# Row sums and two edge cells of a fused graph layer, placed elsewhere in the order of work

**Profiler page.** The page is one execution under the profiler, slowest core; times in us unless marked ns, Lnnn a source line. Parts: engine busy times, 40 slices in busy tenths (PEclk is TensorE's granted clock), DMA queues, the critical chain, the costliest instruction groups (busy, mean ns, idle before and its releaser), DMA issues.

```text
span 441.6 us, 3772 instructions
## 1 busy us (share of the span) xinstructions
PE 401.5 (91%) x1285; PEld 179.0 (41%) x1285; DVE 261.9 (59%) x468; ACT 270.7 (61%) x312; POOL 28.5 (6%) x32
## 2 busy tenths in 40 slices
PE   2999999999985996999999799998999999999980
PEld 2733334544331432444334354343544444444440
DVE  0544440154399768797799957899745664043084
ACT  1375653037877999999999868878665541210134
POOL 1000001000000004000005000022000002001011
PEclk9999999699986998999999999999999999999996
DMA  7979889904505751575202950222022448341003
GB/s 268 357 288 304 324 301 394 388 11 145 240 7 190 256 214 73 190 266 186 95 2 98 400 214 27 95 96 95 0 79 89 165 187 319 125 179 72 0 1 95
DMA packets 22063, 75.46 MB, mean 171 GB/s; under 512 B 2547, under 2 KB 6536, under 8 KB 15764
## 3 DMA queue, kind: packets, MB, share of 16 engines
q1 hardware_dynamic: 21276, 74.76, 46.1%
q10 hardware_dynamic: 760, 0.38, 0.3%
HBM read 74.06 MB, written 1.07 MB: 170 GB/s over the span
## 4 chain that ended last, share of the span: by engine, by line
PE 62%; ACT 17%; DVE 14%; issue 3%; DMA 2%; SPq 0%; ACTq 0%; DVEq 0%
PE ps L1618 16%; PE ps L1663 12%; PE ps L1498 10%; ACT arena L711 8%; ACT arena L704 5%; DVE arena L1205 4%; PE ps L1522 4%; DVE arena L1191 2%; PE ps L1589 2%; ACT arena L676 2%; PE ps L1634 2%; PE ps L1632 2%; PE ps L1638 2%; PE ps L1488 2%; DMA xT<-in_xT 2%
## 5 line engine op out<-in xcount | busy, mean ns | idle before, releaser
L1618 PE MATMUL ps<-arena,x_nat 128*128 128x512 f32 x384 | 178.9, 613 | 10.3 <-DVE arena L1205 8.5
L1205 DVE TENSOR_TENSOR arena<-arena,ring 128x1536 f32<-128x1536 f32 x64 | 112.5, 1758 | 12.4 <-ACT arena L711 12.1
L1618 PEld LDWEIGHTS ps<-arena,x_nat 128*128 128x128 f32 x384 | 72.8, 195 | 102.4 <-issue 85.8
L711 ACT ACTIVATE arena<-arena,top_bias 128x1536 f32<-128x1536 f32 x64 | 100.7, 1574 | 13.2 <-DVE arena L1191 10.5
L704 ACT ACTIVATE arena<-arena,depth_col 128x512 f32<-128x512 f32 x88 | 60.3, 712 | 15.4 <-PE ps L1618 14.9
L1191 DVE TENSOR_SCALAR arena<-arena,depth_col 128x512 f32<-128x512 f32 x104 | 47.7, 492 | 35.2 <-PE ps L1618 33.4
L1663 PE MATMUL ps<-ring,supT 128*128 128x512 f32 x128 | 58.4, 594 | 0.0
L1498 PE MATMUL ps<-ring,x_nat 128*128 128x512 f32 x96 | 47.2, 629 | 0.0
L630 ACT ACTIVATE arena<-ring 128x2048 fp8e4<-128x2048 f32 x16 | 30.4, 1910 | 25.7 <-DVE ring L975 22.7
L1663 PEld LDWEIGHTS ps<-ring,supT 128*128 128x128 f32 x128 | 23.8, 190 | 27.5 <-issue 27.3
L978 DVE TENSOR_SCALAR arena<-ring 128x2048 bf16<-128x2048 f32 x16 | 19.6, 1227 | 19.2 <-PE ps L1508 19.1
(11 more groups left out here) (138 smaller groups left out, 308.2 us busy)
## 6 DMA issues: line engine op xcount, KB each, us to landing
ring<-in_adjT SPq DMA_DIRECT2D x48, 1024.0 KB, 5.1
ring<-in_adj SPq DMA_DIRECT2D x16, 1024.0 KB, 6.7
arena<-rden_rows SPq DMA_DIRECT2D x4, 768.0 KB, 4.0
xT<-in_xT SPq DMA_DIRECT2D x1, 1024.0 KB, 6.7
out<-arena SPq DMA_DIRECT2D x4, 256.0 KB, 2.3
arena<-in_gat_WT SPq DMA_DIRECT2D x1, 192.0 KB, 2.3
arena<-in_level_sel ACTq DMA_DIRECT2D x1, 192.0 KB
wih<-in_edge_WihT SPq DMA_DIRECT2D x1, 192.0 KB, 4.8
```

The lines of the kernel that those rows point to most:

```text
L711: nc.scalar.activation(weights[:, b % ESLOT, :, :], weights[:, b % ESLOT, :, :], ACT.Exp, bias=top_bias[:, 0:1], scale=-1.0).then_inc(S["e ...
L1205: V.tensor_tensor(weights[:, e, :, :], weights[:, e, :, :], adj_block.unsqueeze(1).broadcast_to([P, HEADS, BANK]), ALU.mult).then_inc(S["w ...
L1618: last = mm(ps[:, acc_bank(c, h), :], x_nat[:, j, :], weights[:, j % ESLOT, h, :], start=j == 0, stop=j == NB - 1, skip_group_check=True)
```

**Timings so far.**

- median of 3 runs: 441.6 us
- the profiled execution's own time: 443.43 us
- its span in the trace: 441.6 us
- PE busy: 401.5 us (91%)
- ACT busy: 270.7 us (61%)
- DVE busy: 261.9 us (59%)
- products of the bodies, L1618: 178.9 us
- exponentials, L711: 64 of 1.57 us
- `weigh`, L1205: 64 of 1.76 us
- row sums, L676: 16 of 1.90 us
- mean granted clock of PE: 0.968

**Computes.**

```python
# layer 0; the diagonal of adj is taken out for node_adj and edge_adj
node_support = node_adj_norm @ h
edge_output = gru_cell(node_support, h, edge_Wih, edge_Whh, ...)   # the "edge cell"
for i in range(3):                                                # the "bodies" compute this
    hW = h @ gat_W[i]
    hp, hm = (node_adj > 0) @ hW, (node_adj < 0) @ hW
    e_plus = leaky_relu(concat([hp, hm], 1) @ gat_a[i], 0.2)[:, 0]
    att = softmax(where(edge_adj > 0, e_plus[None, :], -9e15), axis=1)   # e_minus where < 0
    edge_support += att * edge_adj @ hW
node_output = gru_cell(edge_support / 3, h, node_Wih, node_Whh, ...)
x = layernorm(x + de * edge_output + dn * node_output)
# layer 1
rowsum = (adj + eye).sum(axis=1)                                  # the "row sums"
A_norm = rowsum ** -0.5 * (adj + eye) * rowsum ** -0.5
out = layernorm(x + A_norm @ (x @ W.T + b))
```

**Change tried.** DVE sums tiles 2 and 3 ahead of its work on the levels; ACT keeps the other 14 sums and takes tiles 0, 1 and 4 before the first body, tile 5 in block 14, tiles 6 to 9 in the second body and tiles 10 to 15 in the third. The edge cells of the third and the fourth chunk in order move into the first body: PE's gates one at a time after blocks 1 to 4 and 6 to 9, ACT's reads at blocks 4 and 9, DVE's part at blocks 5, 6, 10 and 11. DVE inverts the denominators right after the first `weigh`. PE's wait for the start of that inversion moves from ahead of the first body to the first use of `cell`. SP's loads follow the new order.

```diff
 CONV_BANKS = [0, 1, 2, 6]
 OUT_BANKS = [3, 4, 5, 7]
 EARLY_CONV = 4
+
+VECTOR_SUMS = [2, 3]
+SCALAR_SUMS = [i for i in range(NB) if i not in VECTOR_SUMS]
+SUMS_AT = {5: 14, 6: NB + 2, 7: NB + 6, 8: NB + 10, 9: NB + 14, 10: 2 * NB + 1, 11: 2 * NB + 3, 12: 2 * NB + 6,
+           13: 2 * NB + 8, 14: 2 * NB + 11, 15: 2 * NB + 13}
+EDGE_AT = {2: 1, 3: 6}
 TAIL_CONV = 12
 
 
...
                              x2n[:, TPC * c:TPC * (c + 1), :]).then_inc(S["stored"], 16)
 
             def fast():
+                def tile_summed(i):
+
+                    if i in VECTOR_SUMS:
+                        sp.wait_ge(S["vector_sums"], VECTOR_SUMS.index(i) + 1)
+                    else:
+                        sp.wait_ge(S["rowsum_done"], SCALAR_SUMS.index(i) + 1)
+
                 def sums_tile(i):
 
-                    sp.wait_ge(S["rowsum_done"], i - RING + 1)
+                    tile_summed(i - RING)
                     load(i % RING, t["adj"][i * P:(i + 1) * P, :])
 
                 def square(c, g):
...
             act.wait_ge(S["gate_ready"], 1)
             edge_out(0)
 
-            def column_sums(i, slot):
-
-                need(act, S["rowsum_done"], i)
+            def column_sums(i, slot, done):
+
+                need(act, S["rowsum_done"], done)
                 return nc.scalar.activation(scratch, ring[:, slot, :], ACT.Copy, accum_out=rowsum[:, bass.ds(i, 1)])
 
             def finish(banks):
...
                 def sums_tile(i):
 
                     act.wait_ge(loads[i % RING], 16 * (NB // RING + 1 + i // RING))
-                    column_sums(i, i % RING).then_inc(S["rowsum_done"], 1)
+                    column_sums(i, i % RING, SCALAR_SUMS.index(i)).then_inc(S["rowsum_done"], 1)
 
                 def other_depths(b):
 
...
                     last.then_inc(S["bank_read"], 1)
 
                 edge_candidate(0)
-                for i in range(RING):
-                    sums_tile(i)
+                sums_tile(0)
+                sums_tile(1)
+                sums_tile(4)
                 edge_out(1)
                 first_levels()
                 other_depths(0)
                 other_depths(1)
                 block_exp(0)
                 edge_candidate(1)
-                edge_out(2)
-                block_exp(1)
-                edge_candidate(2)
-                edge_out(3)
-                sums_tile(4)
-                edge_candidate(3)
-                sums_tile(5)
-                act.wait_ge(S["edge_vec"], EDGE_OPS * NC)
                 for b in range(NB * NC):
                     c, j = block_of(b)
-                    if 0 < b < NB * NC - 1:
+                    if b < NB * NC - 1:
                         block_exp(b + 1)
-                    if c < 2 and j % 3 == 2:
-                        sums_tile(6 + 5 * c + j // 3)
+                    for i in SCALAR_SUMS:
+                        if SUMS_AT.get(i) == b:
+                            sums_tile(i)
+                    for i, at in EDGE_AT.items():
+                        if at + 3 == b:
+                            edge_out(i)
+                        if at + 5 == b:
+                            edge_candidate(i)
+                    if b == NB:
+                        act.wait_ge(S["edge_vec"], EDGE_OPS * NC)
                     if b + LOOKAHEAD < NB * NC:
                         other_depths(b + LOOKAHEAD)
                     for k, name, at in CELL_AT:
...
                     i, q, rs = TPC * a + tile, STEPS * a + p, tile_slot(a, tile)
                     if h == 0:
                         act.wait_ge(S["prep"], i + 1)
-                        column_sums(i, rs).then_inc(S["rowsum_done"], 1)
+                        column_sums(i, rs, i).then_inc(S["rowsum_done"], 1)
                     if p == 0:
                         need(act, S["rden_ready"], a)
                     act.wait_ge(S["scored"], q + 1)
...
 
                 edge_gated(0)
                 edge_mixed(0)
+                for i in VECTOR_SUMS:
+                    dve.wait_ge(loads[i], 16 * (NB // RING + 1))
+                    V.tensor_reduce(rowsum[:, i:i + 1], ring[:, i, :], AX_X, ALU.add).then_inc(S["vector_sums"], 1)
                 dve.wait_ge(S["level_split"], 1)
                 V.tensor_scalar(unsat, ps[:, LEVEL_BANK, :], LIMIT, None, ALU.is_lt).then_inc(S["unsat_ready"], 1)
                 dve.wait_ge(S["unsat_ready"], 1)
...
                 depths(0)
                 depths(1)
                 edge_mixed(1)
-                weigh(0)
-                edge_gated(2)
-                edge_mixed(2)
-                invert()
-                edge_gated(3)
-                edge_mixed(3)
                 for b in range(NB * NC):
                     c, j = block_of(b)
-                    if b:
-                        weigh(b)
+                    weigh(b)
+                    if b == 0:
+                        invert()
+                    for i, at in EDGE_AT.items():
+                        if at + 4 == b:
+                            edge_gated(i)
+                        if at + 5 == b:
+                            edge_mixed(i)
                     if c and j == 0 and c > 1:
                         normalise(c - 2, x1[:, TPC * (c - 2):TPC * (c - 1), :])
                     if b + LOOKAHEAD < NB * NC:
...
                               sum_sel[:, :], start=True, stop=True)
                 last.then_inc(S["column_mm"], 1)
 
-            def edge_gates(i):
+            def edge_gates(i, gates="RHIZ"):
 
                 cols = slice(EDGE_CHUNKS[i] * BANK, (EDGE_CHUNKS[i] + 1) * BANK)
                 pe.wait_ge(S["ns_early"], NC if EDGE_CHUNKS[i] == 0 else NC - 1)
-                for n, g in enumerate("RHIZ"):
-                    need(pe, S["edge_read"], 4 * (i - 1) + n + 1)
+                for g in gates:
+                    need(pe, S["edge_read"], 4 * (i - 1) + "RHIZ".index(g) + 1)
                     bank = ps[:, EDGE_BANKS[g], :]
                     columns = slice(GATE_COLS[g] * P, (GATE_COLS[g] + 1) * P)
                     if g != "H":
...
 
                 def cell_use(c, name):
 
+                    if cell_index(c, name) == 0:
+                        pe.wait_ge(S["den_step"], 1)
                     need(pe, S["bank_read"], cell_index(c, name))
                     cols = slice(c * BANK, (c + 1) * BANK)
                     if name[0] == "n":
...
                 pe.wait_ge(S["ns_early"], NC)
                 for h in range(HEADS):
                     row_levels(0, h, ps[:, h, :]).then_inc(S["level_mm"], 1)
-                edge_gates(2)
-                edge_gates(3)
                 row_denominators()
                 pe.wait_ge(S["late_in"], 16 * len(late_loads))
-                pe.wait_ge(S["den_step"], 1)
                 early = iter(range(EARLY_CONV * NC))
                 for b in range(NB * NC):
                     product(b)
+                    for i, at in EDGE_AT.items():
+                        if at <= b < at + 4:
+                            edge_gates(i, "RHIZ"[b - at])
                     for k, name, at in CELL_AT:
                         if at == b:
                             cell_use(k, name)
```

More of the change, by code:

```diff
@@ L294, in build @@
             spread_mm nscore_ready scaled minus_mm minus_out minus_stored minus_in0 minus_in1
-            prep mask_ready rowsum_done paused plus_scored minus_step scored exp_done rden_ready nmin_ready
+            prep mask_ready rowsum_done vector_sums paused plus_scored minus_step scored exp_done rden_ready nmin_ready
             group_ready diag_built bcast_mm bcast_out depth other_depth minus_depth exp_block
@@ L389, in conv_block @@
                     if jb < RING:
-                        sp.wait_ge(S["rowsum_done"], NB - RING + jb + 1)
+                        tile_summed(NB - RING + jb)
                     elif jb < 3 * RING:
@@ L395, in conv_block @@
                     load(jb % RING if jb < 3 * RING else jb - 2 * RING, t["adjT"][jb * P:(jb + 1) * P, :])
-                for i in range(RING, 10):
+                for i in range(RING, 2 * RING):
                     sums_tile(i)
@@ L404, in fast @@
                 denominators(0)
[L405 to L409, removed]
-                                sums_tile(i)
[L411 to L418, removed]
+                sums_tile(8)
+                for g in range(BPG):
+                    square(1, g)
+                sums_tile(9)
+                sums_tile(10)
+                square(2, 0)
+                denominators(1)
+                sums_tile(11)
+                square(2, 1)
+                sums_tile(12)
+                square(2, 2)
+                sums_tile(13)
+                square(2, 3)
+                sums_tile(14)
+                sums_tile(15)
+                square(3, 0)
+                denominators(2)
+                square(3, 1)
+                conv_block(0)
+                conv_block(1)
+                square(3, 2)
+                conv_block(2)
+                conv_block(3)
```

(1 more changed line is left out.)

**Forecast.** The prediction took PE to bound the kernel once the bodies run. First body -8 - 8 + 10.8 + 10 = about +5, second -1.5, third +2: total about +5, likeliest 446 us, between 435 and 456 us.

**Outcome.** Run time went up by 2.0%.

The changed kernel took 454.18 us in the median of four runs (450.32 to 457.09), the kernel before 442.55 us beside it: a ratio of 1.0201, with an interval of 1.0106 to 1.0296. Measured again on another occasion it took 450.78 us against 443.26 us, a ratio of 1.0167 (1.0130 to 1.0203). Ratios and intervals here are estimates from the runs in the fast state, not quotients of the medians. The changed kernel is slower; whether by more than 2%, the intervals leave open. Two of the first four runs, 456.67 and 457.09 us, ran at a mean granted clock of 0.941 where the other six had 0.957 to 0.961; neither was profiled, and what they lost is not explained here.

The account below looks back on a forecast made before the run.

Parts of the forecast that it names:

- The second block starts 8 us earlier, as two edge cells no longer stand ahead of it: First body: with two edge cells gone from ahead of it, the second block starts near 131, not 139.56: -8 us.
- ACT without its sums is worth up to 8 us in the body: First body: fifteen blocks at PE's own 2.6 us take about 40 us where they took 48: up to -8 us.
- PE's gates in the body cost 10.8 us: First body: PE's gates of two chunks, 5.4 us each, now fall inside it: +10.8 us.
- New waits at blocks 4 and 9 cost about 10 us, as ACT stands in line and PE restarts slowly: First body: ACT waits for PE's last gate before the next depths; with DVE's edge work and slow restarts, about +10 us.
- the share given to slow restarts: First body, blocks 4 and 9: slow restarts counted within the about 10 us of new waits, without a size of their own.
- The second body gains 1.5 us by one sum less: Second body: ACT has four sums instead of five: -1.5 us.
- The third body loses 2 us to six sums: Third body: ACT takes six more sums, 12 us, where it had 10.7 us idle: +2 us.
- The total of about +5, 446 us: Whole kernel: about +5 us over the three bodies, likeliest time 446 us.
- The four terms of the first body: First body: earlier second block -8, ACT's sums gone -8, PE's gates +10.8, new waits +10: about +5 us.
- The other side that I named: Waits at blocks 4 and 9 hide, third body's ACT idle holds the sums; first body gives 5 us back: 436 us.

**Why it came out so.**

The main cause is one place in ACT's order. In the first body ACT reads all four gates of an edge cell at the block behind which PE makes the last of them, and the next depths and exponential stand behind those reads. PE's next products hang on those, through DVE's `weigh`. In the first body, taken from its level rows to the node cell's first gate, ACT waited 12.8 us for such gates, against 1.0 us before. With ACT's reads, and DVE's part behind them, two blocks later and all else left, those waits came to 2.1 us, the first body fell from 84.45 to 73.43 us (78.47 before the change), and the kernel went from about 2% slower to no measurable difference (443.12 against 443.18 us, ratio 0.9973, interval 0.9904 to 1.0042). Without these waits the change shortens this body by about 5 us (78.47 to 73.43); with them it is 6 us longer, and the six sums moved into the third body cost 3 us more. The Trainium skill says in "PSUM — Partial Sum Buffer", section "Engine vs sequencer instructions", that the queues of ScalarE, VectorE and GpSimdE are strict FIFO; the trace agrees, with the read of the last gate at 144.72 us after 3.60 us of waiting and the next depths only at 145.30 us, though the buffer that they fill was free since PE ended block 2 at 136.1 us.

Point by point:

- **The second block starts 8 us earlier, as two edge cells no longer stand ahead of it.** Right: 25.07 us after the level rows before, 16.54 us after the change, 8.5 us less. With the sums moved alone it stayed at 25.05 us, so this comes from the edge cells and the earlier inversion, not from the sums.
- **ACT without its sums is worth up to 8 us in the body.** Nearly so: with the sums moved alone the first body took 71.88 us against 78.47, 6.6 us less, and the kernel 440.86 us against 443.18.
- **PE's gates in the body cost 10.8 us.** Right in size: the gates take 0.86 us for each of their matmuls, 10.3 us for both cells. By themselves they only pay for the earlier start: moving the cells with late reads left the first body 1.6 us longer than moving the sums alone.
- **New waits at blocks 4 and 9 cost about 10 us, as ACT stands in line and PE restarts slowly.** The place and the size were right: 11.0 us came back with the late reads. The step that failed is the share given to slow restarts. Along PE the 11.0 us are 6.9 us less of idle time and 4.2 us less of busy time, the latter at a mean granted clock in the stretch of 0.93 in place of 0.88; but with PE's idle times filled by useless matmuls the two slow blocks fell by 1.7 and 2.3 us, and the first body stayed at 84.21 us, since PE then waited for weighed blocks instead. So the slow restarts by themselves cost about 0.2 us. They took up time in which the chain from a gate through ACT's read, depths and exponential and DVE's `weigh` would have kept PE waiting.
- **The second body gains 1.5 us by one sum less.** 1.2 us in the trace; no run changed this sum alone.
- **The third body loses 2 us to six sums.** Too small: 3.1 us in the trace, and 2.8 us came back with these sums cut to 64 columns. The place was right in the main: a read by ACT for which PE waited 2.98 us at the head of the body, and 1.32 us with the short sums.
- **The total of about +5, 446 us.** Low. The trace has +6.9 and the second measurement +7.5 us. The four terms of the first body, as the runs gave them (-8.5, -6.6, +10.3 and +11.0), add up to +6.2, and the trace has +6.0, 1 us more than I put: the sums were worth 1.4 us less and the waits cost 1.0 us more. The third body was 1 us worse too. The three bodies come to +7.9; the 2.1 us less ahead of them and the 1.1 us more behind them stood in no step of mine. The median of the first runs, 454.18 us, lies higher yet because of two runs at a lower mean clock; the range of 435 to 456 us held it, near its end. I gave within 2% the larger chance, and the ratios of 1.0201 and 1.0167 lie on both sides of that border.

The other side that I named (436 us, if the waits hide behind blocks already weighed and ACT's idle time in the third body holds the sums) did not come. With the read right behind the last gate PE had one weighed block left, 2.7 us of work, and read, depths, exponential and weigh took 5.4 us from that gate's end at 144.7 to the next product at 150.1.

What stays open: why two runs of the first four had the lower clock, and the 2 us ahead of the bodies and the 1 us behind them, which go at least in part with the granted clock and which no run here was made for.

**What to carry to other kernels.**

Where one in-order engine reads what another makes, put the read so many steps behind that the result is there when the reader comes to it; a read at the step of its making ties both engines together and uses up the lead between them. Take busy and waiting time of each engine over just the stretch that a change touches, and ask of each wait what it is for. The sum of the two fills the stretch for every in-order engine, so it does not name the one that sets the length; a run that takes one wait away does. Here filling PE's idle time changed nothing, and moving ACT's reads gave 11 us. When a change has two parts, one may gain what the other loses: here the sums alone won 1.0% (interval 0.2 to 1.7%) and the edge cells as placed cost nearly 3%.

**What the hardware showed that I had not expected.**

Behind PE's idle time of 2.88 us the next block took 4.54 us where its like take 2.74, at a granted clock of 0.50 from 151 to 154 us, which is the lower of the clock's two levels, 1.2 GHz; filled with useless matmuls, the same place ran at 1.00, or 2.4 GHz. The Trainium skill puts it so, in "TensorE: Matmul & The Clock Gate", section "Part 1: The HAM clock gate": "the default state is throttled, and activity releases the throttle"; the filled run agrees, with blocks of 2.84 us. But a faster clock gave nothing back, as the stretch took 84.21 us with it and 84.45 us without.
